# A hybrid transformer block on one core: a new plan of slots and PSUM banks

## The diff under test

All steps get new slots, and the banks new roles:

- **Rings.** Main tiles use two banks (0, 1) and `LEAD` is 1. They begin at a = 128.
- **Own banks.** First-pass tiles of both attentions (causal, small) use bank 3 alone, one a slot: causal at a = 0 to 39, small at 232 to 247. Exponent tiles of both use bank 4 alone, one a slot: causal at 31 to 70, small in four groups of four from 263, six slots apart. Both kinds of weighing use bank 5.
- **Other steps** take banks 7 and 2 in turn, in the order of their slots (`use(None, ...)`). `place`, `at` and `count` give each use its bank and number.
- **Distances.** Reads of other steps come one slot after the product (ScalarE's too, which came in the same slot), and dependent products two slots or more apart (gates 91, 93, 95). `count_ranks` takes a tile a slot, and `select` and `diagonals` are slots of their own. Compression: 170, 176, 180.
- **Causal halves.** The maxima of heads 0 to 7 are joined, turned and written to the stack at 21 to 27, those of the others at 41 to 47, each half to its own rows; the first exponent tiles follow the first half.
- **x is loaded twice**: for the layer norm, and again into `xs1` at 47, to which the bias is added in place; the values are projected at 24.
- The key and query stacks of the small attention are loaded at 221 and 223, and wait for the last exponent product of the batch before.
- The plan ends at a = 330, not 245: 822 slots in all, not 737.

Arithmetic and shapes of the tiles stay. Its core (further lines rename banks and counts by `at` and `count`):

```diff
--- before.py
+++ after.py
...
-        RING = (bank[0], bank[1], bank[2])
+        RING = (bank[0], bank[1])
...
+        LEAD = 1
+        STT_LAG = 2
...
-        P_TURN = -36
-        P_Q, P_K = -34, -33
-        P_STORE = -28
-        P_HALF = (-17, -7)
-        P_V = -4
-
-        A1_AT = 8
-        XBO = 19
-        A_TMAX = 29
-        A_ROWS = 32
-        A2_AT = 36
-        A_TURN = tuple(A2_AT + 7 + 5 * g for g in range(NG))
-        WEIGH = tuple(A2_AT + 5 * g + (2, 4, 5)[c] for g in range(NG) for c in range(3))
-        A_OUT = 60
-        A_PROJ = 61
-        A_LNT = 65
-        A_GATE = (66, 67, 68)
-        A_UP = (70, 71, 72)
-        A_DOWN = 74
-
-        F_STATS = 75
-        F_LNT = 78
-        F_Q, F_K, F_KTOK, F_VTOK = 79, 80, 81, 82
-        F_STORE = 84
-        F_HALF = (86, 97)
-        C_SQ = 84
-        C_N2 = 86
-        C_NT = (89, 91)
-        C_WT = 95
-        C_SUM = 98
-        M_AT = 96
+        P_TURN = -34
+        P_Q, P_K = -32, -28
+        P_STORE = -22
+        P_HALF = (-12, 8)
+        P_V = 24
+
+        A1_AT = 0
+        A_JOIN = (21, 41)
+        A_TMAX = (23, 43)
+        A_ROWS = (27, 47)
+        A2_AT = (31, 41, 51, 61)
+        WEIGH = tuple(A2_AT[g] + (6, 10, 12)[c] for g in range(NG) for c in range(3))
+        X_AGAIN = 47
+        XBO = 58
+        A_OUT, A_PROJ, A_STATS, A_LNT = 79, 82, 84, 89
+        A_GATE, A_UP, A_DOWN = (91, 93, 95), (97, 99, 101), 104
+
+        F_STATS, F_LNT = 106, 111
+        F_Q, F_K, F_KTOK, F_VTOK = 113, 115, 117, 119
+        F_STORE = 120
+        F_HALF = (122, 130)
+        C_SQ = (120, 122)
+        C_N2 = 123
+        C_NT = (137, 148)
+        C_WT, C_KW, C_SUM = 170, 176, 180
+        M_AT = 128
         M_END = M_AT + NMAIN
-        R_COL = M_END + 4
-        R_ROW = M_END + 6
-        R_PICK = M_END + 9
-        K_PARTS = M_END + 11
-        S_QLOAD = M_END + 5
-
-        S1_AT = 184
-        S_TMAX = 193
-        S_ROWS = 196
-        S2_AT = 200
-        S_GANG = HPQ + 2
-        S_X2 = 206
-        S_OUT = S2_AT + S_GANG * NG
-        S_PROJ = S_OUT + 1
-        S_LNT = S_PROJ + 4
-        S_GATE = (235, 236, 237)
-        S_UP = (240, 241, 242)
-        S_DOWN = 243
-        S_STORE = 245
+        R_COL, R_ROW, R_PICK = M_END + 6, M_END + 10, M_END + 17
+        K_PARTS = R_PICK + 2
+        K_LOAD, S_QLOAD = 221, 223
+        V_PLACE = 228
+
+        S1_AT = 232
+        S_TMAX = 250
+        S_ROWS = 254
+        S2_AT = tuple(263 + 6 * g for g in range(NG))
+        S_X2 = 270
+        S_OUT, S_PROJ, S_STATS, S_LNT = 294, 300, 307, 313
+        S_GATE, S_UP, S_DOWN = (315, 317, 319), (321, 323, 325), 328
+        S_STORE = 330
         SLOTS = FIRST + NMAIN * (B - 1) + S_STORE + 2
 
+        LEAVE = tuple(a + 13 for a in A2_AT), tuple(a + 7 for a in S2_AT)
+        TURN = tuple(a + 15 for a in A2_AT), tuple(a + 9 for a in S2_AT)
...
+                use(3, z + A1_AT + u, "a1", b, u)
             for u in range(N2):
-                use(3 + u % 2, z + A2_AT + u // 2, "a2", b, u)
-            use(3, z + A_TMAX, "tmax", b)
+                use(4, z + A2_AT[u // G2] + u % G2, "a2", b, u)
+            for h in range(H):
+                use(3, z + S1_AT + h, "s1", b, h)
+                use(4, z + S2_AT[h // HPQ] + h % HPQ, "s2", b, h)
             for g in range(NG):
-                use(5, z + WEIGH[3 * g], "weigh", b, g)
-                use(7, z + A_TURN[g], "turn", b, g)
-            use(7, z + A_OUT, "out", 0, b)
-            use(7, z + A_PROJ, "proj", 0, b)
-            use(7, z + F_Q, "qk", 1, 0, b)
-            use(7, z + F_K, "qk", 1, 1, b)
-            use(7, z + F_KTOK, "tok", 0, b)
-            use(7, z + F_VTOK, "tok", 1, b)
-            for c in range(2):
-                use(7, z + C_NT[c], "norm", c, b)
-            use(7, z + C_WT, "wt", b)
-            use(7, z + C_SUM, "sum", b)
-            use(7, z + R_COL, "col", b)
-            use(7, z + R_ROW, "row", b)
-            use(7, z + R_PICK, "pick", b)
-            for h in range(H):
-                use(3 + h % 2, z + S1_AT + h // 2, "s1", b, h)
-                use(5, z + S2_AT + S_GANG * (h // HPQ) + h % HPQ, "s2", b, h)
-            use(5, z + S_TMAX, "tmax", b)
-            for g in range(NG):
-                use(5, z + S2_AT + S_GANG * g + HPQ, "small", b, g)
-                use(5, z + S2_AT + S_GANG * g + HPQ + 1, "turn", b, g)
-            use(7, z + S_OUT, "out", 1, b)
-            use(7, z + S_PROJ, "proj", 1, b)
+                use(5, z + WEIGH[3 * g], "heads", 0, g, b)
+                use(5, z + S2_AT[g] + 6, "heads", 1, g, b)
...
+        uses.sort(key=lambda e: e[0])
+        place, slot_of = {}, {}
+        written = {k: 0 for k in range(8)}
+        others = 0
+        for slot, k, name in uses:
+            if k is None:
+                k = (7, 2)[others % 2]
+                others += 1
+            place[name] = (k, written[k])
+            slot_of[name] = slot
+            written[k] += 1
...
+                        if a in A_ROWS:
+                            f = A_ROWS.index(a)
+                            i = 2 * b + f
+                            sp.wait_ge(s_mp[0], 2 * (i + 1))
+                            sp.dma_start(nm_dram[0][b][half_heads(f)], nmp[0][0:H2, :, :]).then_inc(s_nd[0], DMA)
+                            sp.wait_ge(s_nd[0], DMA * (i + 1))
+                            sp.dma_start(qst[0][A_SC:A_SC + 3, half_heads(f), :],
+                                         nm_dram[0][b][half_heads(f)].rearrange("h r t -> r h t")
+                                         ).then_inc(s_mrow[0], DMA)
+                        if a == X_AGAIN:
+                            if b:
+
+                                sp.wait_ge(s_x2st, DMA * b)
+                                sp.wait_ge(s_xn[2], 2 * b)
+                            sp.dma_start(xs1[:, :, :], x[b].rearrange("(t p) d -> p t d", p=P)).then_inc(s_xres, DMA)
...
+                        if a == K_LOAD:
+                            if b:
+
+                                sp.wait_ge(s_full[4], count("s2", b - 1, H - 1))
...
+                            if a == A2_AT[u // G2] + u % G2 + 1:
                                 gang, c, js = gang_tile(u)
 
                                 if NG * b + gang:
                                     act.wait_ge(s_pv[0], 3 * (NG * b + gang - 1) + c + 1)
-                                act.wait_ge(s_full[3 + u % 2], turn[3 + u % 2]["a2", b, u] + 1)
+                                act.wait_ge(s_full[4], count("a2", b, u))
                                 act.activation(pT[:, js[0]:js[0] + len(js), c * T:c * T + WIDTH[c]],
-                                               bank[3 + u % 2][:, :].rearrange("p (j q) -> p j q", j=len(js)),
-                                               ACT.Exp).then_inc(s_free[3 + u % 2], 1)
-                        for j in range(NG):
-                            if a == A_TURN[j] - 1:
-                                leave(0, j, b)
+                                               bank[4][:, :].rearrange("p (j q) -> p j q", j=len(js)),
+                                               ACT.Exp).then_inc(s_free[4], 1)
+                        for h in range(H):
+                            if a == S2_AT[h // HPQ] + h % HPQ + 1:
+
+                                if NG * b + h // HPQ:
+                                    act.wait_ge(s_pv[1], NG * b + h // HPQ)
+                                act.wait_ge(s_full[4], count("s2", b, h))
+                                act.activation(p2[h % HPQ][0:NK, :], bank[4][0:NK, :], ACT.Exp).then_inc(s_free[4], 1)
...
+                def count_ranks(b, t):
+                    bk = at("row", b)
+                    row = bank[bk]
+                    dve.wait_ge(s_full[bk], count("row", b))
...
+                        for t in range(NT):
+                            if a == R_ROW + 1 + t:
+                                count_ranks(b, t)
+                        if a == R_ROW + 1 + NT:
+                            select(b)
...
+                def claim(*name):
+
+                    k, before = place[name]
+                    if before:
+                        pe.wait_ge(s_free[k], before)
+                    return bank[k]
...
-                            if a == A1_AT + u // 2:
+                            if a == A1_AT + u:
                                 causal_scores(b, u)
+                        for h in range(H):
+                            if a == S1_AT + h:
+                                small_scores(b, h)
                         for u in range(N2):
-                            if a == A2_AT + u // 2:
+                            if a == A2_AT[u // G2] + u % G2:
                                 causal_minus_max(b, u)
                         for h in range(H):
-                            if a == S1_AT + h // 2:
-                                small_scores(b, h)
+                            if a == S2_AT[h // HPQ] + h % HPQ:
```

(24 more changed lines are left out.)

759 lines of the change are left out of this document (370 added, 389 removed).

## What the kernel has to compute

```
x = x + attn_a(layernorm(x))   # 16 heads of 8, causal, ALiBi bias -(q - k), biases in qkv and out
x = x + ffn(layernorm(x))      # silu(x wg) * (x wu), then wd; hidden 384, weights int / 127
x = x + attn_b(layernorm(x))   # below
x = x + ffn(layernorm(x))      # the same weights again
attn_b: scores = softmax(q k' / sqrt(8)) over 512 x 512, 16 heads
        importance = -0.4 entropy + 0.3 max + 0.3 column sum; take the top 51 tokens
        k, v: those 51 tokens, and 64 groups of 8 tokens averaged by softmax(norm)
        out = softmax(q k_cat' / sqrt(8)) v_cat wo      # 115 keys
```

## Baseline

| | |
|---|---|
| median of 3 runs | 1891.14 us |
| lowest, highest | 1882.32, 1891.96 us |
| the profiled execution | 1875.43 us, span 1873.7 us, mean granted clock 0.717 |
| TensorE busy | 1415.7 us, 76% |
| weight loads | 626.4 us, 33% |
| VectorE busy | 1263.9 us, 67% |
| ScalarE busy | 1010.0 us, 54% |
| GpSimd busy | 541.8 us, 29% |
| DMA moved | 59.25 MB |

### Profiler output for the unedited kernel

One profiled execution on the slowest core, in us unless ns is written; L12 is line 12 of the kernel. 1 busy time (PEld: TensorE's weight loads), 2 busy tenths in 40 slices (PEclk: granted clock), 3 DMA queues, 4 the chain that ended last, 5 costly groups with the idle time before them and its releaser, 6 DMA issues.

```text
span 1873.7 us, 26240 instructions
## 1 busy us (share of the span) xinstructions
PE 1415.7 (76%) x7949; PEld 626.4 (33%) x7949; DVE 1263.9 (67%) x3763; ACT 1010.0 (54%) x2526; POOL 541.8 (29%) x948
## 2 busy tenths in 40 slices
PE   2777896789778877788778877788878888778645
PEld 1333432333334333344234333434333322321312
DVE  1603567986897588867897589857886777786311
ACT  1051376467556656656565755565656567556122
POOL 4102313431344124312443134412321242321101
PEclk9585578668776787778777877778868866755555
DMA  2120210222022110212022101111011002101000
GB/s 59 34 54 6 58 35 18 45 51 43 4 51 53 24 26 29 42 36 45 14 41 54 29 19 52 45 28 27 14 45 28 10 14 61 14 14 17 12 8 6
DMA packets 65629, 59.25 MB, mean 32 GB/s; under 512 B 11936, under 2 KB 63184, under 8 KB 65488
## 3 DMA queue, kind: packets, MB, share of 16 engines
q1 hardware_dynamic: 65488, 57.58, 14.5%
HBM read 39.10 MB, written 18.27 MB: 31 GB/s over the span
## 4 chain that ended last, share of the span: by engine, by line
PE 39%; DVE 27%; issue 12%; ACT 11%; POOL 6%; DMA 2%; SPq 0%; DVEq 0%; ACTq 0%; POOLq 0%
PE bank L1349 7%; DVE junk L1005 6%; PE bank L1309 6%; ACT setup L848 5%; DVE negs L1098 3%; DVE nm L968 3%; POOL xn L669 3%; PE bank L1332 3%; ACT pT L834 3%; PE bank L1277 2%; DVE nm L955 2%; PE bank L1254 2%; PE bank L1301 2%; DVE nml L961 2%; PE bank L1468 2%
## 5 line engine op out<-in xcount | busy, mean ns | idle before, releaser
L848 ACT ACTIVATE setup<-negs,nmB 128x512 f32<-128x512 f32 x512 | 367.5, 718 | 340.5 <-DVE negs L1098 338.9
L698 POOL TENSOR_TENSOR thr<-nmB,lnZ 128x1 f32<-128x1 f32 x512 | 155.0, 303 | 995.9 <-ACT lnZ L852 994.9
L1005 DVE SCALAR_TENSOR_TENSOR junk<-negs,thr,setup 128x512 f32<-128x512 f32 x512 | 400.2, 782 | 6.7 <-POOL thr L698 6.4
L1098 DVE TENSOR_SCALAR_CACHE_REDUCE negs<-bank 128x512 f32<-128x512 f32 x512 | 350.0, 684 | 19.6 <-PE bank L1301 19.2
L1301 PE MATMUL bank<-k_stacks,q_stacks 48*128 48x512 bf16 x512 | 240.4, 477 | 31.7 <-DVE negs L1098 31.5
L834 ACT ACTIVATE pT<-bank 128x512 f32<-128x512 f32 x320 | 173.7, 590 | 118.4 <-PE bank L1262 117.7
L1309 PE MATMUL bank<-setup,rz 128*1 128x512 f32 x1024 | 197.8, 856 | 1.6 <-DVE rz L1116 1.6
L1254 PE MATMUL bank<-q_stacks,k_stacks 55*128 55x384 bf16 (+3 forms) x512 | 134.7, 337 | 29.2 <-ACT pT L834 22.7
L1301 PEld LDWEIGHTS bank<-k_stacks,q_stacks 48*128 48x128 bf16 x512 | 49.6, 100 | 236.0 <-DVE negs L1098 133.0
L1468 PE MATMUL bank<-s_stacks,kcst 51*115 51x512 bf16 x128 | 71.5, 558 | 66.4 <-DVE o L980 38.1
L955 DVE TENSOR_REDUCE nm<-bank 128x4 f32<-128x512 f32 x128 | 86.7, 687 | 47.2 <-PE bank L1229 46.7
(11 more groups left out here) (197 smaller groups left out, 2496.0 us busy)
## 6 DMA issues: line engine op xcount, KB each, us to landing
part_dram<-part SPq DMA_DIRECT2D x16, 768.0 KB, 3.2
q_stacks<-part_dram SPq DMA_DIRECT2D x192, 64.0 KB
k_stacks<-part_dram SPq DMA_DIRECT2D x192, 64.0 KB
s_stacks<-part_dram SPq DMA_DIRECT2D x48, 128.0 KB
x<-in_L_attn_a_x_dram SPq DMA_DIRECT2D x8, 256.0 KB, 7.1
x_dram<-x SPq DMA_DIRECT2D x8, 256.0 KB, 2.2
x<-x_dram SPq DMA_DIRECT2D x8, 256.0 KB, 2.9
out_dram<-x SPq DMA_DIRECT2D x8, 256.0 KB, 2.2
```

The lines of the kernel that those rows point to most:

```text
L698: pool.tensor_tensor(thr[mb % 2][:, h, t:t + 1], nmB[mb % 2][:, h, t:t + 1], lnZ[mb % 2][:, h, t:t + 1], ALU.subtract).then_inc(s_bt, 1)
L848: act.activation(E[:, n % NE, :], negs[n % NS][:, :], ACT.Exp, scale=-1.0, bias=nmB[mb % 2][:, h, t:t + 1], accum_out=Z[mb % 2][:, h, t:t ...
L1005: dve.scalar_tensor_tensor(out=junk[:, :], in0=negs[n % NS][:, :], scalar=thr[mb % 2][:, h, t:t + 1], in1=E[:, n % NE, :], op0=ALU.min, op ...
L1098: dve.tensor_scalar(negs[n % NS][:, :], RING[n % RN][:, :], -1.0, None, ALU.mult, ALU.min, accum_out=nmB[mb % 2][:, h, t:t + 1]).then_inc( ...
```

## Expected

VectorE was taken to bound an even plan: head 295, main part 1349 (1147 us of its work at 85%) and tail 165 sum to 1809 us, by factor 1.0093 1826, said as 1825; 8-in-10 range 1735 to 1935.

## Measured

The edit saved 5.6% of the run time.

The changed kernel takes 1777.19 us (median of 4 runs, 1771.65 to 1780.23), the kernel before 1886.73 beside it; the ratio is 0.9435, 95% interval 0.940 to 0.947. The forecast was 1825. The profiled execution of after spans 1773.8 us.

The account below looks back on a forecast made before the run.

Parts of the forecast that it names:

- Head: Until the first main tile: 295 us against 220, range 265 to 325, from single-bank tiles and 32 more slots.
- Tail: After the last main tile: 151 us grows by 13, to say 165.
- the other three terms: Tail: weighing in its own bank -9 us, exponent tiles beside the last batch's ranks +15, two banks for gates -3.
- Main part: The stretch with main tiles: 1147 us of VectorE work at 85% share, 1349 us; a steady batch 186 us.
- the factor: Whole kernel: the profiled span times 1.0093 gives the median of the runs, 1809 to 1826 us.
- the faster rival: Main part: even work keeps TensorE at full clock, VectorE at 90 to 92%, median 1723 to 1750 us; chance 0.15.
- The cover of the single banks: Main part: VectorE's 1.28 us of main passes between two reductions cover the handover of a one-bank tile.
- The short chains: Main part: results made more slots ahead remove three VectorE waits, 4.3 + 3.8 + 3.5 = 11.6 us a batch.
- bank 7 alone: All other steps through one bank, removed together with the short chains; that part claimed 11.6 us a batch.
- Evenness: Main part: causal tiles over 40 slots, not 20, and small tiles one a slot raise VectorE's share to 85%.
- Ring of two: Main tiles in two banks, not three, scores one slot ahead, not two: costs nothing.
- The slower rival: Main part: single-bank handovers keep TensorE mostly at half clock, 203 us a batch, median 1948 us; chance 0.30.

Follow-up runs that it names:

- a_ends: The changed kernel with first-pass and exponent tiles of batch 0 and of the last three batches' small attention alternating between banks 3 and 4: 1730.49 us, ratio 0.9178.
- run 16: Not a run label: "a run 16 us under the median" means the profiled execution of the kernel before, unedited, which spans 1873.7 us.
- a_dveless: The changed kernel with VectorE's entropy product taken over 256 of the 512 columns of each main tile: 1737.24 us, ratio 0.9178 to the kernel before.
- b_twobanks: The kernel before, slots unchanged, with a ring of two and the freed bank 2 alternating with bank 7 for the other steps: 1817.81 us, ratio 0.9601.
- a_onebank: The changed kernel with all other steps in bank 7 alone, bank 2 unused, ranks and one norm moved to fit: 2123.68 us, ratio 1.1219.
- a_burst34: The changed kernel with causal first-pass tiles two a slot again, in banks 3 and 4, other steps keeping both banks: 1837.14 us, ratio 0.9705.

## Review

### Why the prediction was right, and where it was not

**Head: right, for the reason given.** 295 us predicted, 299.4 measured. Tiles 1.82 and 1.45 us apart were forecast from the earlier trace rows as 1.81 and 1.45, and the parts fit too: slots 0 to 31 took 51 us for 50, slots 31 to 71 took 78 for 75, the rest to the first main tile 114 for 117. a_ends shows by undoing it that the single bank was a cause, 35 us here; the rest of the 79 comes with the longer plan.

**Tail: the total right, the split not.** 165 and 160.6 us, but alternating the banks gave 18 there, where I had put 10 on the single bank; the other three terms were not measured.

**Main part: the size was off.** The term is VectorE's share. I took 85%, 186 us a batch and 1349 in all; measured were 1140.64 / 1314 = 87% over the main part and 90% in the steady batch of 174. With VectorE's 6 us less work that makes 35 us of the 48 by which I was high; the span came out at 1773.8 for 1809. The other 13 are the factor: 1.0093 between the profiled span and the median before, 1777.2 / 1773.8 = 1.0019 after. The profile of before was of a run 16 us under the median, with a short head, and I carried that over as if it were the kernel's. The 90 to 92% of the faster rival came true in the steady batches alone. That 85% was close is partly luck: it was taken from the old plan's best batch, and a_dveless shows that the share is no bound that the time follows.

**The cover of the single banks: not whole.** I said that in the main part a first-pass tile's handover is covered by the main passes. VectorE still waits 13.8 us a steady batch for these tiles; what a second bank would give there was not run.

**The failed step: what carries the gain.** "The short chains ... 11.6 us a batch go": the waits went, but not by longer chains. They were waits for a late TensorE, for den 2.6 us of it at bank 7. Lengthening the chains gave nothing (205.9 for 205.1), and with two banks it cost 8 us a batch. Under the same heading I removed "bank 7 alone", and priced only the waits; the second bank itself I counted at 3 us, in the tail. Giving it to the old plan is worth 61 us of main part (1502.8 to 1441.9) and 15 of tail; taking it from the new one costs 321 of main part. I had read who waits and who was waited for, and not what TensorE itself was standing at. The step that would have found it: ask for each late TensorE result what TensorE did before it, and count how many steps go through the bank.

**Evenness: right in direction, its size open.** From b_twobanks (190.6 us a batch) to after (174.5) 16 us remain, and putting back the causal first-pass bursts costs 18.6; but that edit also shares bank 4, and where it shares it with less it costs 3 to 4.

**Ring of two, nothing: right** in both plans. **The slower rival** didn't come: steady clock 0.83, 0.77 before. But it has its case: a_onebank is at 0.69 in the steady stretch, with TensorE's handovers first among the waits, 2124 us. What it needed was one bank for 47 steps, not one each for tiles with VectorE's main passes between them. (My 131 and 236 us for a batch's TensorE work at full and at half clock don't follow from the rows given: 54% of 160.5 us at full and the durations of the earlier trace rows make 128 and 230. The rival's 203 us would be 198; the forecast doesn't use them.)

**The clock.** The steady batches cycle single banks and run at a higher granted clock than before; the first stretch above, TensorE busy 16.73 of 20 us, is at 1.00, and its influence products all ran at full clock, those of the third stretch at half (duration ns min/median/max, start us):

```profile
L1373 PE MATMUL bank<-setup,rz x16: 590/591/592, 981.7 to 992.5; 128*1 128x512 f32 x16
...
L1373 PE MATMUL bank<-setup,rz x16: 987/1011/1057, 1110.3 to 1126.5; 128*1 128x512 f32 x16
```

By the Trainium skill ("TensorE: Matmul & The Clock Gate", the section on psum-queue depth-cycling) small idle gaps between groups as banks are cycled make the clock swing. The trace agrees that it swings (0.68 to 1.00 in one batch), not that a single bank for a kind of tile makes it worse.

### What to carry to other kernels

When a late TensorE result is what an engine waits for, look at what TensorE stood at before, above all at a bank through which many small steps go: a second bank there was worth 4% with no slot moved, and the denser plan lost 19% when it was taken away. Where other work covers the handover matters for a bank that one kind of tile has alone: in the head and tail, where little runs beside, it cost 53 us, and alternating there gave the best kernel of the study; beside the main tiles the plan still ran at 174 us a batch, with 13.8 us of waits for such tiles left to try. Before spending the share of the busiest engine as if it were the bound, shorten its work and look: here 16 us less of it a batch gave 5.4 on average over the main part.

### What the runs showed of the hardware that was not expected

**A clock row can be wrong for a stretch.** Stretch 52 to 120 us of after and of a_dveless, which are the same program there:

```profile
52.00:120.00 68.00, 40.01 (x179) 17.79 (x180) 28.40 (x64) 7.33 (x13) 8.92 (x10) 0.53 0.10 19
```

```profile
52.00:120.00 68.00, 40.45 (x178) 17.88 (x178) 28.33 (x64) 7.04 (x12) 8.91 (x10) 1.00 0.11 19
```

The granted clock is given as 0.53 and 1.00, and the 64 products of the diagonal tiles (line 1285) have a median of 311 ns in both; in the steady batch of after the same product has a median of 216 ns. The rows of that product, after in both stretches and a_dveless in the first:

```profile
L1285 PE MATMUL bank<-k_stacks,q_stacks x64: 216/311/311, 55.3 to 118.3; 52*128 52x128 bf16 x64
...
L1285 PE MATMUL bank<-k_stacks,q_stacks x64: 213/216/311, 980.1 to 1077.3; 52*128 52x128 bf16 x64
```

```profile
L1285 PE MATMUL bank<-k_stacks,q_stacks x64: 283/311/311, 55.4 to 118.6; 52*128 52x128 bf16 x64
```

So most of these ran at the lower of the two levels (1.2 GHz) in both, and I take the 1.00 for a gap in the records. a_dveless's clock of 0.781 for the whole run is too high for the same reason; two of its executions, 1730.5 and 1730.9 us long, are given as 0.781 and 0.727. The duration of one form of product, 216 or 311 ns here, 590 or 1061 for the influence product, is a second meter of the clock. By it the clock of the first eight slots of a_burst34 is right: 0.61, influence products of 1011 to 1057 ns, where after has 590 to 592.

**The same program, another clock.** After's batch 3 and 4 and the same batches of a_ends hold the same instructions. After gives them 174.0 and 174.1 us, both at 0.83 of full clock, a_ends 172.6 and 180.4 us at 0.86 and 0.78. Why a batch keeps the one or the other, no run here shows.
